# One graph-attention layer, float32: the order of the first loads (W in three pieces, wq ahead of x's tile 0)

## What was changed

W's load was in two halves of two chunks each; it becomes the first chunk, the second chunk and the last two, each with a semaphore of its own. The second chunk is issued ahead of x's tiles 2 and 3, which stood directly behind the first half. The load of wq is issued ahead of x's tile 0, and VectorE turns tile 0 behind the four parts of wq and not ahead of the sums of W.

```diff
--- before.py
+++ after.py
@@ -108,7 +108,7 @@
         adj_loaded = [sem("adj_loaded0"), sem("adj_loaded1")]
 
         x_tile1_loaded, x_tiles23_loaded, x_tile0_loaded = sem("x_tile1_loaded"), sem("x_tiles23_loaded"), sem("x_tile0_loaded")
-        w_loaded = [sem(f"w_loaded{h}") for h in range(2)]
+        w_loaded = [sem(f"w_loaded{i}") for i in range(3)]
         wq_loaded = [sem(f"wq_loaded{h}") for h in range(2)]
         wk_loaded = [sem(f"wk_loaded{j}") for j in range(4)]
         identity_ready = sem("identity_ready")
@@ -248,10 +248,13 @@
             for q in quadrants:
                 queue.dma_start(x_quads[q * Q:(q + 1) * Q, blocks_of], x_cols[0, q, :, blocks_of]).then_inc(loaded, 16)
 
-        def load_w(queue, quadrants, h):
+
+        W_PIECES = (slice(0, 1), slice(1, 2), slice(2, C))
+
+        def load_w(queue, quadrants, i):
             for q in quadrants:
-                queue.dma_start(w_raw[q * Q:(q + 1) * Q, h * H:(h + 1) * H],
-                                w_rows[q, :, h * H:(h + 1) * H]).then_inc(w_loaded[h], 16)
+                queue.dma_start(w_raw[q * Q:(q + 1) * Q, W_PIECES[i]],
+                                w_rows[q, :, W_PIECES[i]]).then_inc(w_loaded[i], 16)
 
         def load_front(queue, quadrants):
 
@@ -318,12 +321,13 @@
                 sp.sem_inc(stored[slot], 16)
 
             load_front(sp, (0, 1))
+            load_w(sp, range(C), 1)
             load_tiles(sp, range(C), 2, 3, x_tiles23_loaded)
-            load_w(sp, range(C), 1)
+            load_w(sp, range(C), 2)
             load_quads(wk_quads[:, 0:C], wk_cols[0], wk_loaded[0])
-            load_tiles(sp, range(C), 0, 0, x_tile0_loaded)
             for h in range(2):
                 sp.dma_start(wq_raw[:, h * H:(h + 1) * H], wq_rows[:, h * H:(h + 1) * H]).then_inc(wq_loaded[h], 16)
+            load_tiles(sp, range(C), 0, 0, x_tile0_loaded)
             for j in range(1, C):
                 load_quads(wk_quads[:, C * j:C * j + C], wk_cols[j], wk_loaded[j])
             load_turned(0)
@@ -615,7 +619,7 @@
                 nc.scalar.copy(wkT[:, :, HIGH, j * P:(j + 1) * P], wk_turned_chunk[j]).then_inc(wk_high, 1)
 
             def w_part(c):
-                act.wait_ge(w_loaded[c // H], 16 * C)
+                act.wait_ge(w_loaded[min(c, 2)], 16 * C)
                 nc.scalar.copy(w_rows_of(c, HIGH), two_rows(w_raw[:, c, :])).then_inc(w_high, 1)
 
             def w_sum_part(n):
@@ -1066,12 +1070,12 @@
             tile_part(2, 1)
             tile_part(3, 2)
             turn_wk(0)
-            turn_tile(0, x_tile0_loaded)
             add_w()
             wq_part(0)
             wk_part(0)
             for j in range(1, C):
                 wq_part(j)
+            turn_tile(0, x_tile0_loaded)
             turn_wk(1)
             v_part(0, FIRST_TILES[0], 0)
             wk_part(1)
```

## The computation

```python
# x 128 x 64 x 512, adj 128 x 64 x 64, weight, wq, wk 512 x 512, all float32 but adj (int32)
output = jnp.einsum('bni,io->bno', feature, weight)
q = jnp.einsum('bni,io->bno', feature, wq)
k = jnp.einsum('bni,io->bno', feature, wk)
alpha = jnp.einsum('bno,bmo->bnm', q, k)
alpha = jnp.maximum(alpha, 0.0) * (graph != 0).astype(alpha.dtype)
alpha = jax.nn.softmax(alpha, axis=1)
result = _layernorm(x + jnp.einsum('bnm,bmo->bno', alpha, output), axis=-1)
```

## The kernel as it stood

| | |
|---|---|
| time, median of 3 runs | 463.46 us (463.24 to 464.05) |
| the profiled execution's own time | 463.69 us |
| its span | 461.8 us |
| PE busy | 450.6 us (98%) |
| PEld, DVE, ACT, POOL busy | 93%, 73%, 57%, 71% |
| chain that ended last | PE 90%, POOL 3%, SPq 2%, DMA 1%, ACT 1%, DVE 1% |
| mean granted TensorE clock | 0.996 of full speed |

### Its profile

One profiled execution on the slowest core, in us unless ns is written; L12 is line 12 of the kernel. 1 busy time (PEld: TensorE's weight loads), 2 busy tenths in 40 slices (PEclk: granted clock), 3 DMA queues, 4 the chain that ended last, 5 costly groups with the idle time before them and its releaser, 6 DMA issues.

```text
span 461.8 us, 9294 instructions
## 1 busy us (share of the span) xinstructions
PE 450.6 (98%) x3343; PEld 429.8 (93%) x3343; DVE 336.9 (73%) x618; ACT 263.3 (57%) x443; POOL 327.4 (71%) x292
## 2 busy tenths in 40 slices
PE   7999999999999999999999999999999999999994
PEld 6788998999999999999999999999999999999973
DVE  4889798767768676776876677677767767766766
ACT  4645444766573746566483756648375674737342
POOL 1103979788879697787969778787978778796213
PEclk9999999999999999999999999999999999999998
DMA  8943341686280726336081734508063540402222
GB/s 204 241 124 74 109 94 23 145 219 207 48 232 9 203 83 165 120 69 211 4 243 40 182 102 88 195 18 249 19 182 102 116 168 0 182 1 102 81 92 92
DMA packets 72806, 55.88 MB, mean 121 GB/s; under 512 B 20560, under 2 KB 55376, under 8 KB 72784
## 3 DMA queue, kind: packets, MB, share of 16 engines
q1 hardware_dynamic: 72336, 55.20, 43.6%
q10 hardware_dynamic: 448, 0.39, 0.3%
HBM read 38.80 MB, written 16.78 MB: 120 GB/s over the span
## 4 chain that ended last, share of the span: by engine, by line
PE 90%; POOL 3%; SPq 2%; DMA 1%; ACT 1%; DVE 1%; issue 0%; POOLq 0%; DVEq 0%; ACTq 0%
PE product L366 58%; PE attended L366 9%; PE attended L456 9%; PE raw_logits L419 9%; PE raw_logits L421 3%; DMA x_sb<-in_L_gnn_wq 1%; PE raw_logits L366 1%; POOL xT L1259 1%; SPq L249 1%; POOL t_raw L1306 1%; ACT x_sb L687 1%; SPq L253 1%; SPq L286 0%; PE attended L439 0%; POOL t_split L1310 0%
## 5 line engine op out<-in xcount | busy, mean ns | idle before, releaser
L1259 POOL TENSOR_TENSOR xT<-halfT,xT 128x1024 fp32r<-128x1024 f32 x30 | 72.2, 2428 | 62.5 <-ACT xT L603 62.5
L366 PE MATMUL product<-w_split,xT 128*128 128x256 f32 (+1 forms) x624 | 98.0, 307 | 0.6 <-DVE xT L868 0.6
L1310 POOL TENSOR_TENSOR t_split<-t_raw,t_split 128x512 fp32r<-128x512 f32 x60 | 77.2, 1301 | 28.9 <-ACT t_split L661 28.9
L366 PEld LDWEIGHTS product<-w_split,xT 128*128 128x128 f32 x624 | 86.2, 190 | 6.2 <-DVE xT L868 1.1
L366 PE MATMUL product<-t_split,m_split 128*128 128x256 f32 x720 | 91.2, 283 | 0.5 <-POOL t_split L1310 0.5
L366 PEld LDWEIGHTS product<-t_split,m_split 128*128 128x128 f32 x720 | 89.4, 192 | 1.9 <-issue 0.6
L366 PE MATMUL product<-xT,m_split 128*128 128x256 f32 (+1 forms) x588 | 80.7, 292 | 0.0
L366 PEld LDWEIGHTS product<-xT,m_split 128*128 128x128 f32 x588 | 76.9, 191 | 3.2
L984 DVE TENSOR_TENSOR x_sb<-attended,x_sb 128x512 f32<-128x512 f32 x60 | 39.7, 683 | 34.2 <-PE attended L456 34.0
L419 PE MATMUL raw_logits<-xT,zT 128*128 128x256 f32 x256 | 60.9, 329 | 0.0
L421 PE MATMUL raw_logits<-xT,zT 128*128 128x128 f32 x256 | 57.0, 223 | 0.0
(11 more groups left out here) (106 smaller groups left out, 724.3 us busy)
## 6 DMA issues: line engine op xcount, KB each, us to landing
x_sb<-in_x SPq DMA_DIRECT2D x16, 1024.0 KB, 5.1
x_quads<-in_x SPq DMA_DIRECT2D x60, 256.0 KB, 4.5
out<-x_sb SPq DMA_DIRECT2D x15, 1024.0 KB, 4.4
adj_sb<-in_adj SPq DMA_DIRECT2D x128, 16.0 KB, 1.8
t_raw<-in_L_gnn_wk SPq DMA_DIRECT2D x16, 64.0 KB, 4.0
x_sb<-in_L_gnn_wq SPq DMA_DIRECT2D x2, 512.0 KB, 6.0
out<-x_sb SPq DMA_DIRECT2D x4, 256.0 KB, 2.0
x_sb<-in_L_gnn_weight SPq DMA_DIRECT2D x6, 128.0 KB, 3.8
```

The source lines that it names most:

```text
L366: mm = nc.tensor.matmul(bank, stationary(c, s), moving(c, t), start=(starts and c == 0 and s == t), stop=(c == last and s == LOW), skip_gr ...
L1259: nc.gpsimd.tensor_tensor(xT[:, slot, h * H:(h + 1) * H, LOW, :], halfT[:, h], xT[:, slot, h * H:(h + 1) * H, HIGH, :].bitcast(F32), ALU.s ...
L1310: nc.gpsimd.tensor_tensor(t_split[:, i, :, LOW, :], t_raw[:, i], t_split[:, i, :, HIGH, :].bitcast(F32), ALU.subtract).then_inc(t_low, 1)
```

## Expected

The prediction took the first 30 us as bound by one in-order load queue up to wq's second half; 463.46 us less 0.18 us kept gave about 463.3 us, range 462.4 to 464.4 us.

## Timing with the edit

The edit hardly moved the run time (+0.18%).

| | before | after |
|---|---|---|
| time, median of 20 runs each | 463.58 us (463.24 to 466.04) | 464.37 us (464.10 to 465.46) |
| ratio | | 1.0018, 95% interval 1.0011 to 1.0025 |
| the profiled execution's own time | 463.69 us | 464.49 us |
| its span | 461.8 us | 462.5 us |

The change makes the kernel slower by 0.79 us. In 4 of the 20 runs after, the mean granted TensorE clock was 0.991 to 0.992 and the time 465.2 to 465.5 us; the other 16 had 0.995 to 0.998 and 464.1 to 464.5 us.

The account below looks back on a forecast made before the run.

Parts of the forecast that it names:

- wq issued as late as before, with fewer bytes ahead of it, landing about 1 us earlier: First 30 us, load queue: tile 0's four issues (256 KB) move behind wq, four of W's come ahead; wq lands about 1 us earlier.
- Little of that can be kept, since ScalarE's and VectorE's lists set wq's rests: Before m's first product: ScalarE's casts and VectorE's rests of wq limit its gain to at most 0.45 us.
- VectorE's last rest of wq still ends at 20.39 us: VectorE's list before m: wq's rests start at 17.23 us and end at 20.39 us, taken from the kernel before.
- The turn of tile 0 takes 0.69 us of VectorE ahead of wk's second part, and 0.18 us of slack is left: Before m's second product (about 23.64 us): the turn moves wk's second part's end to 23.46 us, leaving 0.18 us of the gain.
- The sum: Whole kernel: 463.46 us less the 0.18 us left at m's second product, about 463.3 us.
- The way to a slower end: First loads: W's rest, wk's first part or tile 0 land late, VectorE's row about 1.2 us back, 464.6 us; slower: chance 0.15.

## Review

### Why the prediction was wrong

The prediction said 463.3 us, a gain of 0.18 us; the kernel took 464.37 us against 463.58 us, slower by 0.79 us (ratio 1.0018, interval 1.0011 to 1.0025). That 464.37 us lies just inside the stated range, which ended at 464.4 us, does not save the forecast: its direction was wrong.

The main cause: with W's load cut in three, W's rest (its third and fourth chunk) landed at 11.30 us and not at about 10.3 us, and what leads to m hangs on it. ScalarE's cast of W's third chunk started 0.96 us later, and m, the product of wq and wk that every group of rows needs, was done 0.66 us later. With W's load put back in two halves, and wq's new place and the later turn of tile 0 kept, the kernel took 463.61 us against 463.65 us before, no difference; with the three pieces alone it took 465.00 us. In the five profiled kernels with wq and the turn of tile 0 in their new places (the change itself, W in halves, W in halves with four other small issues, W's second chunk issued by ScalarE, and TensorE's wait filled with products on zeros) m ended 21.19 to 21.25 us after that cast started, whether it started at 10.99 or at 11.57 us. So the pieces are shown to be the cause, and W's rest to be the way.

How the pieces delay W's rest is shown only in part. The cut adds four issues to the one queue on which the first loads wait. Each takes about 0.47 us of SyncE (0.43 us and a gap of 0.04 us), so x's tiles 2 and 3 and W's rest, which stand behind them, were issued about 2 us later (tiles 2 and 3 from 4.80 us on and not from 2.77 us). In the first 8 us the DMA engines were busy 57% of the time instead of 76% and moved 161 instead of 198 GB/s, which reads as a shortage of issues, not of bandwidth; and with W in halves but four 16 KB issues of the adjacency put in the same place the kernel took 464.45 us. Against the queue as the whole cause stands the kernel in which ScalarE issued the second chunk: W's rest was issued as early as before (by 6.58 us), the DMA engines were busy 78% of the first 8 us, and still W's rest landed at about 11.2 us and the kernel took 464.52 us. That kernel had waits of its own, as the second chunk came too late for ScalarE, which cast it at 8.45 us and W's third chunk at 11.57 us; W's rest by itself would have held that cast to 11.2 us. It is one execution, and in the slowest of twelve with W in halves W's rest, issued in time, landed at about 11.0 us as well. Whether four more transfers among the first loads delay W's rest by their place on the queue or by their work for the DMA engines stays open.

- **wq issued as late as before, with fewer bytes ahead of it, landing about 1 us earlier.** Right: the second half landed 5.3 us after its issue at 11.0 us, and not 6.7 us after one at 10.9 us, so about 1.4 us earlier, and TensorE turned it at 16.92 us and not at 17.70 us.
- **Little of that can be kept, since ScalarE's and VectorE's lists set wq's rests.** Right, and more so than predicted: nothing that shows was kept. With W in halves, in the one execution that was profiled, the slowest of twelve, TensorE had finished its first products at 20.17 us and waited 0.58 us for VectorE.
- **VectorE's last rest of wq still ends at 20.39 us.** This is the step that failed. The prediction named that W's rest was issued later and that the sums of W hang on it, but gave it no term in the sum and left it to the rival. In the changed kernel ScalarE's cast of W's third chunk started at 11.32 us and not at 10.36 us, as W's rest had landed only then. Tiles 2 and 3 were late as well (turned at 8.92 and not at 8.40 us), but their casts on ScalarE were done at 10.88 us and did not hold that cast up. The 0.96 us went unchanged through GpSimd's rests and VectorE's sums of W. A third of it was taken up behind them, and the last rest of wq ended at 21.03 us, 0.64 us late. TensorE, ready at 20.13 us thanks to wq, waited 0.96 us for it.
- **The turn of tile 0 takes 0.69 us of VectorE ahead of wk's second part, and 0.18 us of slack is left.** The size of the turn was right (0.70 us), and the slack follows from rows that the prediction took as fixed. With wq's rests 0.64 us late it was overdrawn: TensorE waited 0.37 us ahead of m's second product. Moving the turn behind wk's second part took that wait away, and m's first two products took 5.74 us and not 6.01, 0.27 us less. With W in halves the turn stood in the same place and the kernel lost nothing that shows (463.61 us), so the turn alone is not the cause; that it would cost nothing with wq's rests on time is not shown in a profile, as they ended at 20.70 us in the one that was taken.
- **The sum.** m ended 0.66 us later than before (32.54 us against 31.88 us). The turn's place is 0.27 us of it, by the kernel with the turn moved, and the late rests of wq are the other 0.39 us. What is between the 0.66 us of the trace and the 0.79 us of the medians is not placed.
- **The way to a slower end.** The prediction had the mechanism as its strongest rival, W's rest late behind the added issues, at 464.6 us; that is what happened, at 464.37 us. It put VectorE's row 1.2 us back, where 0.64 us was measured. It was given 0.15, though the row of issues alone, four times 0.47 us ahead of W's rest, put its last issue at 8.5 us and not at 6.6 us.

The Trainium skill, "DMA: Bandwidth & Descriptors", section "Issuing engines are not separate DMA queues", calls the sequencer's time to start a DMA usually small beside the DMA itself. Beside the time to landing this case's trace agrees in part: an issue took 0.47 us of SyncE, and W's pieces of 64 KB from that queue landed 2.2 us (median) after their issue began. Beside the time for the bytes alone it does not agree at this size: at the 198 GB/s of the first 8 us before, 64 KB take 0.33 us.

### What to carry to other kernels

While the first loads come in, count issues as well as bytes. Here four more issues put what stood behind them on the queue 2 us back, and the load that mattered landed 0.96 us later. The piece that is brought forward must be one that something waits for (here TensorE was on its first 16 products on zeros until about 8 us anyway). When a load is moved up that ends the chain of waits, look for the other inputs of the same result and what sets them: here the rests of wq hung on the sums of W through two engines' lists, which were done only 0.45 us before wq's own path, and when these lists slipped they became the path.

### What the runs showed of the hardware that was not expected

Where TensorE waited 2.82 us for tile 2 (W in three pieces alone, profiled execution of 465.71 us), the granted clock was 1.00 up to 10 us and 0.96 from 10 to 12 us, fell to 0.50, the lower level of 1.2 GHz, from 12 to 14 us, and was 1.00 again from 16 us on; the 21 products at that place took 6.68 us and not 5.07 us. After waits of 0.65 us (before), 1.53 us (after) and 1.97 us (W in halves with the adjacency's issues) the profiled executions show 1.00 there. Runs with a mean clock of 0.991 or 0.992 were about 1 us longer: 4 of 20 in the changed kernel and 4 of 12 each with the turn moved and with the adjacency's issues, but also 2 of 34 and 1 of 23 of the kernel before, and none of 12 with W back in halves. That these runs lost their clock at the same place was not seen, as none of them was profiled.

The same 512 KB of W's rest took unlike times from the start of the last issue to landing: 3.1 us in the changed kernel (issued by 8.61 us), 4.1 us in the kernel before (by 6.62 us), 4.8 us in the slowest execution with W in halves (by 6.60 us, behind the same issues as before), and 5.1 us where ScalarE issued the second chunk beside SyncE's loads (by 6.58 us).
